# Graph network in five layers: types of the query product picked by masks behind the product

## The edit

One product of a tile with the weights of all three types, 384 columns, goes to one of four PSUM banks. ScalarE writes the part of type 0, scaled by that type's mask per partition (node), to `qn`; VectorE adds the parts of types 1 and 2, each with its mask. VectorE's mask step ahead of the product falls away in this pass, and with it the masked tiles and GpSimd's wait. The pass of TensorE is written out for all 49 tiles; ScalarE and VectorE go in loops of four tiles.

```diff
-        FREE_SLOTS = off[0] // (4 * ROW)
...
+        def fours(eng, body):
+            for k in range(4):
+                body(k, k)
+            with eng.Fori(0, (TILES - 5) // 4) as it:
+                for k in range(4):
+                    body(it * 4 + (4 + k), k)
+            body(TILES - 1, (TILES - 1) % 4)
...
-                    if isinstance(q, int) and q == FREE_SLOTS:
-                        hold(pool, s_qn, l * TILES + TILES)
...
             def queries(l):                       # TensorE
-                def body(t, b, pair):
-                    pe.wait_ge(s_hmq, l * TILES + t + 1)
-                    if not is_first(t, 2):
-                        pe.wait_ge(s_qn, l * TILES + t - 1)
-                    for t3 in range(NT):
-                        last = pe.matmul(ps[:, 6 + b, 0:D], hmT[:, b, t3, :], wq[:, t3, :],
-                                         start=(t3 == 0), stop=(t3 == NT - 1))
-                    last.then_inc(s_qp, 1)
-                tiles(pe, body)
+                def body(t, place):
+                    if not is_first(t, 4):
+                        pe.wait_ge(s_qn, l * TILES + t - 3)
+                    pe.matmul(ps[:, 4 + place, 0:NT * D], hT[:, t, :],
+                              wq[:].rearrange("p t c -> p (t c)"), start=True, stop=True).then_inc(s_qp, 1)
+                for t in range(TILES):
+                    body(t, t % 4)
                 pe.wait_ge(s_qn, l * TILES + TILES)
...
             def queries(l):                       # ScalarE
-                    act.copy(qn[:, at(t), :].rearrange("p a c -> p (a c)"), ps[:, 6 + b, 0:D]).then_inc(s_qn, 1)
-                tiles(act, body)
+                    act.activation(qn[:, at(t), :].rearrange("p a c -> p (a c)"), ps[:, 4 + place, 0:D], ACT.Copy,
+                                   scale=tmask[:, at(t), 0:1].rearrange("p a b -> p (a b)")).then_inc(s_qa, 1)
+                fours(act, body)
...
             def queries(l):                       # VectorE
-                def body(t, b, pair):
-                    if not is_first(t, 2):
-                        dve.wait_ge(s_qp, l * TILES + t - 1)
-                    by_type(t, b).then_inc(s_hmq, 1)
-                tiles(dve, body)
+                def add_type(t, place, t3):
+                    qrow = qn[:, at(t), :].rearrange("p a c -> p (a c)")
+                    return dve.scalar_tensor_tensor(out=qrow, in0=ps[:, 4 + place % 4, t3 * D:(t3 + 1) * D],
+                                                    scalar=tmask[:, at(t), t3:t3 + 1].rearrange("p a b -> p (a b)"),
+                                                    in1=qrow, op0=ALU.mult, op1=ALU.add)
+                def body(t, place):
+                    if not is_first(t):
+                        add_type(t - 1, place - 1, 2).then_inc(s_qn, 1)
+                    dve.wait_ge(s_qa, l * TILES + t + 1)
+                    add_type(t, place, 1)
+                    dve.drain()
+                fours(dve, body)
+                add_type(TILES - 1, TILES - 1, 2).then_inc(s_qn, 1)
                 dve.wait_ge(s_qn, l * TILES + TILES)
```

More of the change, by code:

```diff
@@ L201, in gnn @@
         s_hT = sem("h_transposed_copied")
-        s_hmq = sem("masked_for_q")
+        s_qa = sem("q_of_type_0_in_place")
         s_qp = sem("q_product")
@@ L268, in tiles4 @@
                 body(k, k % 4)
+        def fours(eng, body):
[5 more added lines that the diff above has]
+            body(TILES - 1, (TILES - 1) % 4)
+        assert TILES % 4 == 1
         by_dve = ((0, 11), (11, 22), (22, 33))
```

## The computation

```python
N, E, D, H, HD = 6250, 100000, 128, 4, 32
NT, ET, L = 3, 6, 5
def typed_linear(x, types, W):
    out = jnp.zeros((x.shape[0], W.shape[-1]), x.dtype)
    for t in range(W.shape[0]):
        out = out + jnp.where((types == t)[:, None], x @ W[t], jnp.float32(0.0))
    return out
# in each layer
k = typed_linear(x, ntype, Wk).reshape(n, H, HD)
q = typed_linear(x, ntype, Wq).reshape(n, H, HD)
v = typed_linear(x, ntype, Wv).reshape(n, H, HD)
kw = typed_linear_heads(k[src], etype, att)
a = jnp.sum(kw * q[dst], axis=-1) * pri[:, etype].T / np.float32(np.sqrt(HD))
# softmax of a over the edges of each target node gives w
m = typed_linear_heads(v[src], etype, msg) * w[:, :, None]
h = jax.ops.segment_sum(m, dst, num_segments=n).reshape(n, D)
h = typed_linear(h, ntype, Wa)          # then mixed with x by a gate per type
```

## Where the time went without the edit

| what | value |
|---|---|
| time, median of 3 | 6474.43 us (6471.51 to 6485.19) |
| span of the profiled execution | 6470.6 us |
| TensorE busy | 4658.5 us, 72% |
| VectorE busy | 4967.9 us, 77% |
| ScalarE busy | 4069.0 us, 63% |
| GpSimd busy | 4216.8 us, 65% |
| gathers of GpSimd (line 567) | 4085, 3958.6 us busy, 1383.4 us idle before them |
| query products (line 716) | 1470 passes of TensorE in five layers |

### One profiled run, no edit

One profiled execution on the slowest core, in us unless ns is written; L12 is line 12 of the kernel. 1 busy time (PEld: TensorE's weight loads), 2 busy tenths in 40 slices (PEclk: granted clock), 3 DMA queues, 4 the chain that ended last, 5 costly groups with the idle time before them and its releaser, 6 DMA issues.

```text
span 6470.6 us, 170540 instructions
## 1 busy us (share of the span) xinstructions
PE 4658.5 (72%) x33358; PEld 3972.0 (61%) x33359; DVE 4967.9 (77%) x14638; ACT 4069.0 (63%) x10772; POOL 4216.8 (65%) x4619
## 2 busy tenths in 40 slices
PE   7766666697666666976666679766666797666676
PEld 6656555576655665766665567665555676655663
DVE  6677777776777777777777777777777778777777
ACT  3466666645666666456666654666666547666665
POOL 1577777526777775277777743777777347777774
PEclk9888888898888888988888889888888898788877
DMA  6433333353333333533333335333333353333332
GB/s 219 145 108 106 107 107 107 89 237 108 107 107 107 107 106 99 235 100 107 107 107 107 108 119 216 101 107 107 107 107 107 140 195 102 106 106 107 106 107 61
DMA packets 305707, 782.53 MB, mean 121 GB/s; under 512 B 105615, under 2 KB 138740, under 8 KB 304532
## 3 DMA queue, kind: packets, MB, share of 16 engines
q0 software_dynamic: 196080, 535.69, 28.4%
q1 hardware_dynamic: 109092, 241.62, 9.9%
HBM read 572.56 MB, written 195.88 MB: 119 GB/s over the span
## 4 chain that ended last, share of the span: by engine, by line
PE 29%; DVEq 22%; issue 18%; DVE 17%; POOL 7%; DMA 4%; ACT 2%; ACTq 1%; POOLq 0%; SPq 0%
DVEq L1475 7%; POOL rows L567 7%; DVEq L1465 6%; PE ps L705 5%; PE ps L867 4%; PE ps L900 4%; DMA rows<-table,idx_now 3%; PE ps L905 3%; PE ps L729 3%; DVEq L287 3%; PE ps L716 3%; PE ps L699 2%; DVE prod L1459 2%; DVE oh L1352 2%; DVE wmsg L1436 1%
## 5 line engine op out<-in xcount | busy, mean ns | idle before, releaser
L567 POOL DMA_INDIRECT rows<-table,idx_now x4085 | 3958.6, 969 | 1383.4 <-issue 1140.2
L1017 ACT ACTIVATE prod<-iota_n,dloc 128x128 bf16<-128x128 f32 x6240 | 1983.4, 389 | 21.0 <-issue 1.8
L899 PE MATMUL ps<-zeros,identb 128*128 128x132 bf16 x2080 | 517.6, 249 | 1441.2 <-DVE wmsg L1436 1207.9
L867 PE MATMUL ps<-qn,ohT 128*128 x8320 | 1446.1, 328 | 81.3 <-issue 62.8
L867 PEld LDWEIGHTS ps<-qn,ohT 128*128 128x128 f32 x8320 | 1266.7, 232 | 161.5 <-issue 143.4
L899 PEld LDWEIGHTS ps<-zeros,identb 128*128 128x128 bf16 x2080 | 226.6, 109 | 1615.1 <-issue 1478.9
L1022 ACT ACTIVATE ohf<-prod,ones 128x512 f32<-128x512 bf16 x1040 | 750.6, 722 | 717.2 <-PE ps L905 630.1
L900 PE MATMUL ps<-wmsg,ohf 128*128 128x132 f32 x4160 | 1122.4, 358 | 0.0
L905 PE MATMUL ps<-wmsg,ohf 128*128 128x132 f32 x4160 | 979.2, 324 | 0.0
L1432 DVE TENSOR_TENSOR wmsg<-rows,weight 128x512 f32<-128x512 f32 x980 | 680.1, 694 | 332.9 <-issue 308.0
L1459 DVE TENSOR_TENSOR prod<-ps,rows 128x512 f32<-128x512 f32 x1040 | 715.1, 688 | 259.1 <-DMA rows<-table,idx_now 126.2
(11 more groups left out here) (169 smaller groups left out, 5582.5 us busy)
## 6 DMA issues: line engine op xcount, KB each, us to landing
table<-rows SPq DMA_DIRECT2D x245, 768.0 KB, 3.3
stage<-table SPq DMA_DIRECT2D x8320, 1.0 KB
rows<-table,idx_now POOLq DMA_INDIRECT x4085
rows<-in_node_type SPq DMA_DIRECT2D x5, 2613.0 KB, 10.6
rows<-stage SPq DMA_DIRECT2D x65, 128.0 KB
rows<-in_node_type SPq DMA_DIRECT2D x5, 512.0 KB, 4.4
out<-h SPq DMA_DIRECT2D x3, 704.0 KB
idx_row<-row_of SPq DMA_DIRECT2D x65, 0.5 KB
```

What stands on the lines that cost most here:

```text
L567: pool.indirect_dma_start(out=rows[:, slot, j, :], out_offset=None, in_=table, in_offset=bass.IndirectOffsetOnAxis(ap=idx_now[:, half, c:c ...
L867: last = pe.matmul(ps[:, 2 + b, j * P:(j + 1) * P], ohT[:, b, j, :], qn[:, at(ts[j]), :].rearrange("p a c -> p (a c)"), start=True, stop=True)
L899: pe.matmul(bank[:, AW:2 * AW], identb[:], zeros[:], start=True, stop=True)
L1017: act.activation(squares[:, turn % 2, j * P:(j + 1) * P], iota_n[:], ACT.Square, bias=dloc[:, at(4 * q + j)], scale=-1.0)
```

## On the chip

New time over old: 1.0027, so close to no change.

The changed kernel takes 6492.12 us (median of 20 runs, 6479.24 to 6504.18) against 6474.76 us (median of 20) before: ratio 1.0027, 95% interval 1.0021 to 1.0033. It is 17.4 us slower. The profiled execution has a span of 6486.6 us, 16.0 more than before.

The account below looks back on a forecast made before the run. GpSimd's gathers, one every 1.25 us, bound the edge stage through the release of the first ring slot; at 0.84 us per tile a 41 instead of 49 us pass gives about 37 us over five layers: 6438 us, range 6413 to 6466.

Parts of the forecast that it names:

- the shorter pace: Query pass: about 1.0 us per tile was to fall to 0.84, so 49 tiles take 41 us instead of 49.
- The removed wait: GpSimd early in layer 0: removing its 4.07 us stop brings nothing by itself; the 8.18 us stop grows by as much.
- What sets the layer: Edge stage: the first ring slot's release counts, hanging on the query pass's end; 7 to 8 us sooner in layer 0.
- VectorE's time per tile: Query pass: two operations at 0.61 us, from nine that took 2.75, plus an estimated 0.2 for drain and waits.
- The end of the pass: Layer 0: first slot released 41.6 us after the hold on it ended, a distance taken from the kernel before.
- two wide passes: TensorE in the query pass: two long passes per tile instead of six short ones, estimated at 0.75 to 0.85 us.
- way to the other side: Query pass: wide passes at 1.09 us per tile, low clock; about 4 us longer per layer, 6495 us; slower 0.08.

## Looking back

### Why the prediction was wrong

A gain of about 37 us was forecast, and the kernel became 17.4 us slower (6474.76 to 6492.12 us, ratio 1.0027, interval 1.0021 to 1.0033).

**The main cause.** The query pass did not get shorter, because VectorE's instruction stream in the loop paces it at 1.03 us per tile (about 1.0 before), and the pass now ends with VectorE's sums behind the last product instead of a copy by ScalarE. VectorE began to clear the accumulator for the edges 5.15 us after the start of TensorE's last product pass in each of layers 0 to 3, against 2.68 us before. GpSimd, which paces the edge stage with a gather every 1.25 us, therefore got the first ring slot back later: 94.79 us after its first gather instead of 91.38 in layer 0, 13.1 us later in five layers. From there to the last scores the layers took the same time as before (4832.3 us, and 4832.5 after), so the delay went into the end time in full: 13.1 of the 16.0 us by which the profiled spans differ. Nearly all of it is work behind the last product (25.6 instead of 13.4 us in five layers); the shorter pace that should have paid for it many times over stayed out. This split is read from the two traces; no run took away the work behind the last product alone.

**The removed wait: right.** The prediction held that GpSimd's wait at the tenth ring slot is worth nothing by itself, as GpSimd would only stop longer at the full ring. The stops of layer 0 were 4.07 and 8.18 us before and a single one of 16.07 after. With the wait put back into the changed kernel it took 6491.94 us, the same as the 6492.12 without.

**What sets the layer: right, with a limit.** The prediction took the gain from the release of the first slot. With VectorE's loop turned every twelve tiles instead of every four, and twelve tiles instead of four written out ahead of it, same arithmetic, the releases came 21.6 us earlier in the sum and the kernel took 6475.04 us, 17.1 us less. These releases are 8.6 us earlier than before the change as well, where the time is the same. With one of VectorE's two sums left out they came 22.5 us earlier than in the changed kernel, but only 8.4 us arrived: the gathers themselves took 19.4 us more (3968.3 against 3948.9).

**VectorE's time per tile: this step failed.** The prediction put two operations at 0.61 us, from nine that took 2.75 us in the output stage, and 0.2 us for drain and waits; 0.84 us per tile, a little above the 0.81 of these two, was to give a pass of 41 us. It measured 0.75 + 0.17 us in three tiles of four and 0.75 + 0.58 in the fourth, (3 x 0.92 + 1.33) / 4 = 1.02, and the starts give 1.03. The nine operations stood in the tiles written out ahead of that stage's loop, whose addresses are constants, and so did not show what a turn of the loop and computed addresses cost. That is the missing size: with the pass written out in the last layer alone VectorE did 36 operations in 12.23 us, 0.68 us per tile, and the release there came 78.84 us after the first gather instead of 90.83; the kernel took 6482.68 us. In that layer the two sums of a tile overlap by 0.08 us and take the 0.61 us of the forecast, and 0.07 us follow for the drain. The written-out pass is below the forecast of 0.84, so the plan of the pass was sound and its loop spoiled it.

The trace has the loop's work in VectorE's own queue, at the line of the sums (number, then min/median/max in ns, first and last start in us). The changed kernel:

```profile
L1250 DVEq FUSED_REGOPS  x484: 53/76/110, 209.0 to 5343.5; - x162
L1250 DVEq ALU_OP  x176: 40/40/47, 209.4 to 4077.1; - x176
```

With the last layer written out 352 fused and 176 further register operations are left, none of them in that layer:

```profile
L1250 DVEq FUSED_REGOPS  x352: 65/91/110, 207.3 to 4071.1; - x176
L1250 DVEq ALU_OP  x176: 40/40/47, 207.7 to 4071.3; - x176
```

The starts in the queue put a drain (245 of them, median 0.36 us) at the end of each tile, which ends with the second sum, then a register operation of 0.065 us, then the next tile's first sum: that is the idle time of 0.17 us. At a turn of the loop its own register operations and its branch come behind the drain as well, which makes 0.58 us. Written out, the next sum starts 0.07 us after the last one, right behind the drain. The Trainium skill says on its page "Perfetto Trace Analysis", section "Sequencer Loop", that an engine's sequencer reads the next instruction, pushes it into a queue if it is an engine instruction, and starts executing it in ucode if it is a control instruction; the trace agrees, as the idle times of 0.17 and 0.58 us carry no releaser and lie where those operations run. The pass was not run without the drain, so how much of the loop's cost hangs on it stays open.

**The end of the pass: this step was left out.** The prediction took the distance from the last query tile to the release (41.6 us) from the kernel before and shifted it. That distance held (40.3 us before and 40.6 us after, from the clearing of the accumulator), but the sum had no term for two sums per tile that still lie behind the last product. That is 2.4 us per layer. The written-out last layer shortens the 5.15 us only to 4.35.

**TensorE: on the high side, and not what paced the pass.** The estimate was 0.75 to 0.85 us for two wide passes. In the written-out layer they started 0.645 us apart at a granted clock of 1.00, until VectorE's 0.68 us held them. The forecast's way to the other side, wide passes at 1.09 us and a low clock at the start, gave nearly the measured time (6495 us), but by chance, as its mechanism did not occur: the clock granted from 208 to 252 us was 1.00 before and after, and TensorE waited for VectorE.

**What stays open.** From the releases to the last scores the five layers took between 4828 and 4848 us in the six traces, one of each kernel; what moves this stretch was not tried. 2.7 us of the spans' difference lie outside the edge stages: 0.7 us before the first gather, 1.0 between the layers (from a layer's last score to the next first gather) and 1.1 behind the last scores. Between the layers the writing of the next table took 2.3 us more in four layers (from VectorE's first scaling of keys to its last, 615.8 us before, 618.1 after, and 617 to 619 in all four kernels made from the changed one) and the rest less. What in the change makes that was not tried.

### What to carry to other kernels

Price an operation from rows in a loop of the same kind: a group of rows from written-out tiles has neither the turn of the loop nor computed addresses. Here a tile of two operations of 0.35 us took 0.68 us written out, 0.92 us in the loop, and 0.41 us more at each turn. An engine that moves from ahead of a product to behind it adds its last tiles to the end of the pass, even at the same pace. When a wait is removed, look for the next stop of the same engine first, and ask what ends that one.

### What was not expected of the hardware

Leaving out one of two 0.35 us operations per tile shortened VectorE's loop by only 0.09 us per tile (1.03 to 0.94), as the three register operations that ran beside it then came behind the drain. A turn of VectorE's loop cost about 0.41 us beyond a tile inside it, with four tiles in the turn (0.58 against 0.17) as with twelve (0.59 against 0.18). The same 4085 gathers took 3944.6 us in sum with the wait put back and 3968.3 us with one sum left out, in kernels that differ only in the query pass. The median gather took 946 or 947 ns in all six traces; the spread is in the longer ones (451 above 960 ns with the wait put back, 514 with one sum left out). GpSimd had no stop over 0.5 us between a layer's release and its last gather in any of them, so the spread lengthens that stretch. It is one trace of each kernel; whether the spread comes with the kernel or with the run is not shown.
